# Row sums of the exponentials on VectorE instead of ScalarE's accumulator, all layer remainders on VectorE, and a new order of units

**Trace summary.** The page is one execution under the profiler, slowest core; times in us unless marked ns, Lnnn a source line. Parts: engine busy times, 40 slices in busy tenths (PEclk is TensorE's granted clock), DMA queues, the critical chain, the costliest instruction groups (busy, mean ns, idle before and its releaser), DMA issues.

```text
span 1479.8 us, 30278 instructions
## 1 busy us (share of the span) xinstructions
PE 1428.1 (97%) x10252; PEld 1211.6 (82%) x10252; DVE 1110.9 (75%) x2442; ACT 764.0 (52%) x2422; POOL 245.0 (17%) x225
## 2 busy tenths in 40 slices
PE   7998999999999999999999999999999999999896
PEld 6787887888888888888888888888888888878795
DVE  6575677777786777777777787777767877777787
ACT  6582274472835628265382744628265282744631
POOL 3212011021110201102021210211102011120110
PEclk9999999999999999999999999999999999999998
DMA  6111201101011020201102011010111202011000
GB/s 202 61 38 44 79 23 59 64 28 71 21 57 64 28 92 0 84 36 57 64 28 71 21 57 64 28 71 21 57 64 44 77 10 89 21 57 43 30 22 22
DMA packets 27397, 76.51 MB, mean 52 GB/s; under 512 B 2784, under 2 KB 15072, under 8 KB 27360
## 3 DMA queue, kind: packets, MB, share of 16 engines
q1 hardware_dynamic: 27360, 76.04, 14.8%
HBM read 51.65 MB, written 24.38 MB: 51 GB/s over the span
## 4 chain that ended last, share of the span: by engine, by line
PE 72%; DVE 9%; issue 8%; ACT 6%; POOL 3%; ACTq 0%; DMA 0%; DVEq 0%; POOLq 0%; SPq 0%
PE bank_n L1217 37%; PE bank_s L1217 11%; PE bank_u L1460 8%; PE bank_s L1364 4%; PE bank_n L1470 4%; PE bank_s L1357 2%; ACT pr L778 2%; PE bank_o L1377 2%; DVE xn L1061 1%; POOL xn L670 1%; DVE hT_hi L1128 1%; PE bank_o L1385 1%; POOL rs L677 1%; DVE pr L1029 1%; DVE nmax L1034 1%
## 5 line engine op out<-in xcount | busy, mean ns | idle before, releaser
L778 ACT ACTIVATE pr<-pr,nmax 128x128 f32<-128x128 f32 x768 | 297.4, 392 | 58.4 <-DVE nmax L1034 55.7
L1217 PE MATMUL bank_n<-hT_hi,w_hi 128*128 128x512 f32 (+1 forms) x576 | 234.8, 408 | 12.7 <-DVE nT_lo L1072 7.0
L1217 PE MATMUL bank_n<-hT_hi,w_lo 128*128 128x512 f32 (+1 forms) x576 | 224.9, 390 | 0.0
L1217 PE MATMUL bank_n<-hT_lo,w_hi 128*128 128x512 f32 (+1 forms) x576 | 224.8, 390 | 0.0
L1072 DVE TENSOR_TENSOR nT_lo<-bank_n,nT_hi 128x512 fp32r<-128x512 f32 x180 | 123.8, 688 | 91.3 <-ACT nT_hi L808 91.0
L808 ACT ACTIVATE nT_hi<-bank_n 128x512 fp32r<-128x512 f32 x180 | 106.4, 593 | 149.1 <-PE bank_n L1217 146.9
L1029 DVE SCALAR_TENSOR_TENSOR pr<-bank_s,bias 128x512 f32<-128x512 f32 x192 | 131.5, 685 | 60.6 <-PE bank_s L1357 54.5
L1217 PEld LDWEIGHTS bank_n<-hT_hi,w_hi 128*128 128x128 f32 x576 | 108.8, 189 | 51.2 <-DVE nT_lo L1072 10.5
L778 ACT ACTIVATION_READ_ACCUMULATOR pr<-pr,nmax 128x1 f32 x768 | 146.2, 190 | 0.0
L670 POOL TENSOR_TENSOR xn<-xn,oT 128x512 f32<-128x512 f32 x48 | 61.9, 1290 | 495.2 <-DVE oT L1043 495.2
L1034 DVE TENSOR_REDUCE nmax<-pr 128x4 f32<-128x512 f32 x192 | 131.8, 686 | 6.6
(11 more groups left out here) (197 smaller groups left out, 3201.1 us busy)
## 6 DMA issues: line engine op xcount, KB each, us to landing
xn<-xn_in SPq DMA_DIRECT2D x16, 768.0 KB, 5.0
cs<-xT_in SPq DMA_DIRECT2D x15, 768.0 KB, 4.4
out_dram<-xn SPq DMA_DIRECT2D x15, 768.0 KB, 4.1
pr<-out_dram SPq DMA_DIRECT2D x15, 768.0 KB, 4.3
out_dram<-cs SPq DMA_DIRECT2D x15, 768.0 KB, 4.2
adj<-adj_in SPq DMA_DIRECT2D x16, 256.0 KB, 2.9
adjT<-adjT_in SPq DMA_DIRECT2D x16, 256.0 KB, 2.6
hl<-wl_in SPq DMA_DIRECT2D x2, 576.0 KB, 4.7
```

The lines of the kernel that those rows point to most:

```text
L778: last = eng.activation(pr[:, q % 3, b, :], pr[:, q % 3, b, :], ACT.Exp, bias=nmax[:, q % 3, b:b + 1], accum_out=rsum[:, c, b, j:j + 1])
L1217: last = eng.matmul(out, a(c), b(c), start=(c == 0 and n == 0), stop=(c == DC - 1 and n == 2))
```

**Timings so far.**

| | before |
|---|---|
| time, median of 3 | 1481.36 us (1480.36 to 1483.7) |
| the profiled execution's own time | 1481.52 us |
| its span in the trace | 1479.8 us |
| TensorE matmuls busy | 1428.1 us (97%) |
| VectorE busy | 1110.9 us (75%) |
| ScalarE busy | 764.0 us (52%) |
| GpSimd busy | 245.0 us (17%) |
| TensorE on the chain that ended last | 72% |

**Computes.**

```python
q, k, v = (split_heads(x @ W + b) for W, b in ((Wq, bq), (Wk, bk), (Wv, bv)))
scores = q @ k.T / sqrt(32) + beta * adj
scores = where(adj > 0, scores, -9e15)
probs = softmax(scores, axis=-1)
x = layernorm(x + merge_heads(probs @ v))

h = x
for l in range(2):
    u_left = h @ (h @ W_left[l].T).T / sqrt(384)
    u_right = h @ (h @ W_right[l].T).T / sqrt(384)
    u = u_left * triu(adj) + u_right * triu(adj, 1).T
    e = exp(u) * adj
    attention = e / (e.sum(axis=2, keepdims=True) + 1e-10)
    ctx = attention @ (h @ W_lin[l].T + b_lin[l])
    h = relu((ctx - mean) / (std(ddof=1) + 1e-3) * a[l] + b[l])
x = layernorm(x + h)
```

**Patch.** The four exponentials of a head no longer write row sums through ScalarE's accumulator. Instead, VectorE has a new unit Q that sums the head's 128x512 exponentials in one reduction, over all four graphs at once. Unit O, which takes the reciprocal, now waits for these sums, and so does everything that overwrites a slot of `pr` (unit S three heads later, unit W, and the load of x1 in the groups after the first).

The remainder of the first 128 rows of the second layer's input was taken on GpSimd (the other two on VectorE); now VectorE takes all three. The lists of units of all engines are written anew. In the middle list of TensorE, for example, the projections (1, A, 0) to (1, A, 2) of the next group stand farther ahead, among the last transpositions of the attention.

```diff
                 elif u[0] == "Q":
...
                     for b in range(GB):
                         last = eng.activation(pr[:, q % 3, b, :], pr[:, q % 3, b, :], ACT.Exp,
-                                              bias=nmax[:, q % 3, b:b + 1], accum_out=rsum[:, c, b, j:j + 1])
+                                              bias=nmax[:, q % 3, b:b + 1])
                     last.then_inc(exp_ok, 1)
...
                     if some(n := g * NQ + q - 2):
                         eng.wait_ge(pt_mm, n)
+                        eng.wait_ge(rsum_ok, n)
...
+                elif u[0] == "Q":
+
+                    q = u[1]
+                    c, j = divmod(q, HPC)
+                    eng.wait_ge(exp_ok, g * NQ + q + 1)
+                    eng.tensor_reduce(rsum[:, c, :, j], pr[:, q % 3, :, :], AX.X, ALU.add).then_inc(rsum_ok, 1)
                 elif u[0] == "O":
 
                     c = u[1]
-                    eng.wait_ge(exp_ok, g * NQ + HPC * (c + 1))
+                    eng.wait_ge(rsum_ok, g * NQ + HPC * (c + 1))
                     eng.reciprocal(rden[:, c % 2, :], rsum[:, c, :, :].rearrange("p b j -> p (b j)")).then_inc(rden_ok, 1)
...
-                elif u == ("W", 0):
-
-                    eng.wait_ge(h1_hi_ok, h * DC + 1)
-                    eng.tensor_tensor(hT_lo[:, 0, :], x_pr[:, 0, :], hT_hi[:, 0, :].bitcast(F32),
-                                      ALU.subtract).then_inc(h1_lo0_ok, 1)
...
                     eng.tensor_copy(hT_hi[:, c, :], x_pr[:, c, :]).then_inc(h1_hi_ok, 1)
-                    if c > 0:
-                        eng.wait_ge(h1_hi_ok, h * DC + c + 1)
-                        eng.tensor_tensor(hT_lo[:, c, :], x_pr[:, c, :], hT_hi[:, c, :].bitcast(F32),
-                                          ALU.subtract).then_inc(h1_lo12_ok, 1)
+                    eng.wait_ge(h1_hi_ok, h * DC + c + 1)
+                    eng.tensor_tensor(hT_lo[:, c, :], x_pr[:, c, :], hT_hi[:, c, :].bitcast(F32),
+                                      ALU.subtract).then_inc(h1_lo_ok, 1)
```

More of the change, by code:

```diff
@@ L393, in graph_blocks @@
         oT_ok = sem("oT_ok")
+        rsum_ok = sem("rsum_ok")
         on_mm = sem("on_mm")
@@ L428, in graph_blocks @@
         h1_hi_ok = sem("h1_hi_ok")
-        h1_lo0_ok = sem("h1_lo0_ok")
-        h1_lo12_ok = sem("h1_lo12_ok")
+        h1_lo_ok = sem("h1_lo_ok")
         fa_ok = sem("fa_ok")
@@ L443, in graph_blocks @@
             for n in ("n_mm", "n_hi", "n_lo", "hl_mm", "hl_sb", "u_mm", "u_sb", "ut", "ue", "e"))
-        half_c_mm, half_c_sb, half_st, half_mv, half_sc, half_sd, half_y, half_yT, half_h1, half_h1_hi, half_h1_lo0, half_h1_lo12 = (
+        half_c_mm, half_c_sb, half_st, half_mv, half_sc, half_sd, half_y, half_yT, half_h1, half_h1_hi, half_h1_lo = (
             [sem(f"half_{n}{p}") for p in range(2)]
-            for n in ("c_mm", "c_sb", "st", "mv", "sc", "sd", "y", "yT", "h1", "h1_hi", "h1_lo0", "h1_lo12"))
+            for n in ("c_mm", "c_sb", "st", "mv", "sc", "sd", "y", "yT", "h1", "h1_hi", "h1_lo"))
         half_fa, half_fb, half_res, half_stf, half_mvf, half_vef, half_rsf, half_out = (
@@ L542, in load_x1 @@
                 if isinstance(h, int) and h == 0:
-                    eng.wait_ge(h1_lo0_ok, h + 1)
-                    eng.wait_ge(h1_lo12_ok, (h + 1) * 2)
+                    eng.wait_ge(h1_lo_ok, (h + 1) * DC)
                 else:
                     eng.wait_ge(pt_mm, (h + 2) * NQ)
+                    alone(eng)
+                    eng.wait_ge(rsum_ok, (h + 2) * NQ)
                     alone(eng)
@@ L625, in half_unit @@
                 graphs = slice(2 * p, 2 * p + 2)
-                if u == ("w", p, 0):
-                    cols = cols_of(p)
-                    eng.wait_ge(half_h1_hi[p], 1)
-                    eng.tensor_tensor(hT_lo[:, 0, cols], x_pr[:, 0, cols], hT_hi[:, 0, cols].bitcast(F32),
-                                      ALU.subtract).then_inc(half_h1_lo0[p], 1)
-                elif u == ("f", p, 5):
+                if u == ("f", p, 5):
                     eng.wait_ge(half_vef[p], 1)
@@ L644, in unit @@
                 h = g
-                if u[0] in "ywf":
+                if u[0] in "yf":
                     half_unit(u)
@@ L742, in half_unit @@
                     eng.wait_ge(pt_mm, G * NQ)
+                    eng.wait_ge(rsum_ok, G * NQ)
                     eng.wait_ge(res1_ok, h * GB)
@@ L832, in unit @@
                     eng.wait_ge(pt_mm, 2 * NQ if isinstance(h, int) and h == 0 else (h + 1) * NQ)
+                    eng.wait_ge(rsum_ok, 2 * NQ if isinstance(h, int) and h == 0 else (h + 1) * NQ)
                     if some(n := h * GB):
@@ L925, in half_unit @@
                     eng.tensor_copy(hT_hi[:, c, cols], x_pr[:, c, cols]).then_inc(half_h1_hi[p], 1)
-                    if c > 0:
-                        eng.wait_ge(half_h1_hi[p], c + 1)
-                        eng.tensor_tensor(hT_lo[:, c, cols], x_pr[:, c, cols], hT_hi[:, c, cols].bitcast(F32),
-                                          ALU.subtract).then_inc(half_h1_lo12[p], 1)
+                    eng.wait_ge(half_h1_hi[p], c + 1)
+                    eng.tensor_tensor(hT_lo[:, c, cols], x_pr[:, c, cols], hT_hi[:, c, cols].bitcast(F32),
+                                      ALU.subtract).then_inc(half_h1_lo[p], 1)
                 elif u[0] == "f":
@@ L1022, in unit @@
                         eng.wait_ge(pt_mm, n)
+                        eng.wait_ge(rsum_ok, n)
                     if q < 3 and not (isinstance(g, int) and g < 2):
-                        if q == 0:
-                            eng.wait_ge(h1_lo0_ok, g)
-                        else:
-                            eng.wait_ge(h1_lo12_ok, (g - 1) * 2 + q)
+                        eng.wait_ge(h1_lo_ok, (g - 1) * DC + q + 1)
                     eng.wait_ge(bias_ok, g + 1)
@@ L1242, in layer_input @@
                             eng.wait_ge(x1T_lo_ok, h * DC + c + 1)
-                        elif c == 0:
-                            eng.wait_ge(half_h1_lo0[p], 1)
                         else:
-                            eng.wait_ge(half_h1_lo12[p], c)
+                            eng.wait_ge(half_h1_lo[p], c + 1)
                     cols = slice(m * P, (m + 1) * P)
@@ L1421, in layer_input @@
                             eng.wait_ge(x1T_lo_ok, h * DC + c + 1)
-                        elif c == 0:
-                            eng.wait_ge(h1_lo0_ok, h + 1)
                         else:
-                            eng.wait_ge(h1_lo12_ok, h * 2 + c)
+                            eng.wait_ge(h1_lo_ok, h * DC + c + 1)
                     cols = slice(m * P, (m + 1) * P)
```

**Outcome.** Run time went down by 1.1%.

The changed kernel took 1466.18 us (median of 4 runs, 1465.2 to 1467.23), the kernel before 1481.73 us beside it; the ratio is 0.9893, with a 95% interval of 0.9877 to 0.9908. That is 15.6 us faster. The profiled span fell from 1479.8 to 1463.5 us, by 16.3 us.

What follows compares the result with a forecast made beforehand. TensorE was taken to bound the kernel; of at most 7.0 + 4.2 = 11.2 us of waits, 5 to 6 us would go and about 1 us be lost, net about 5 us: 1476.5 us, 8 in 10 between 1466 and 1488 us.

Steps and rivals of the forecast that it cites:

- TensorE bounds the kernel, and ScalarE's slack matters only through TensorE's waits: Where the change acts, TensorE is busy nine tenths or more in nearly every slice; hardly any removed ScalarE work sets the end.
- the wait for `nT_lo` is the loop's only regular one: TensorE in the loop: its only regular wait is for nT_lo, 7.0 us over 13 waits.
- an exponential unit falls from 2.33 to 1.57 us: ScalarE, per head: dropping the accumulator reads saves 0.76 us, 146.2 us in all, and relieves waits for exponentials and copies.
- the waits which quicker exponentials can take away are at most 11.2 us, of which about half will go: TensorE's waits for nT_lo, 7.0 us, plus transpositions' waits for exponentials, 4.2 us; 5 to 6 us of these expected gone.
- About 1 us lost behind VectorE: New waits behind in-order VectorE, where the sums hold back pr slots and reciprocals, cost about 1 us.
- 17 us if it gets too dense: Attention stretch: VectorE work 0.69 us late once or twice in each of 16 groups, giving 1493 us; slower by over 0.2%: 0.25.
- 1255 us: VectorE's busy time, from 1110.9 us, with 192 reductions of about 132 us and GpSimd's remainders added; 85% of the span.
- No term in the sum for the remainders that moved from GpSimd to VectorE: Remainders moved from GpSimd were counted in VectorE's busy time only, with no gain or loss of their own.

**Why the prediction was right in direction and too small in size.**

The forecast was a gain of about 5 us; 15.6 us were measured (1481.73 to 1466.18 us), at the lower edge of the stated range, 1466 to 1488 us.

**What made the kernel faster.** ScalarE's exponential units got shorter, and new lists of work turned that into more gain while hiding the new sums. Four kernels without sums on VectorE, with and without accumulators in the old and the new lists, show it (all beside the same kernel before, about 1482.7 us):

| | accumulators | no accumulators, no sums |
|---|---|---|
| old lists | 1482.98 us (the kernel before), turn 89.50 us | 1471.92 us, turn 88.98 us |
| new lists | 1503.02 us, turn 90.75 us | 1466.43 us, turn 88.53 us |

A turn is the time from one group to the next in the loop, which runs 13 times; it is read from start to start of the same transposition.

Dropping the accumulators gains 11.1 us in the old lists and 36.6 us in the new. The new lists lose 20.0 us with accumulators and gain 5.5 us without. The real change, new lists with the sums on VectorE, took 1466.18 us. The two main parts are therefore not terms of a sum. The main cause is the relief of ScalarE: of the two it is the only one that gains alone, 11.1 us, and without it the new lists lose. Of these 11.1 us the loop has 13 x 0.52 = 6.8; once ScalarE is relieved, the new lists take 13 x 0.45 = 5.9 us more off the loop. So in the loop itself the two steps, in this order, gain about as much.

Outside the loop a part of the gain goes with TensorE's clock, which the prediction did not touch. In the profiled execution before it was granted at 0.50 (1.2 GHz) for 20.4 us ahead of the last matmul, in that of the changed kernel for 6.8 us; in the closing it fell to 0.50 within a wait of TensorE of 4.39 us before, and stayed at 1.00 through one of 1.81 us now. The mean granted clock was 0.989 to 0.991 in the executions before and 0.993 or 0.994 in those of the changed kernel, so the difference goes with the kernels and not with one execution. The opening and closing gained 3.4 us in the profiles; what of that is the clock stays open.

**That TensorE bounds the kernel, and ScalarE's slack matters only through TensorE's waits,** was right. In the loop 0.99 us per turn were gained. The largest piece, 0.78 us, came at the place where the next product waited for the remainder `nT_lo` of the product before it.

**That the wait for `nT_lo` is the loop's only regular one** was wrong. TensorE also waited 13 times, 3.8 us in total, for ScalarE's context copies `cs`, and at that place about 0.5 us per turn of distance are gone in the changed kernel.

**That an exponential unit falls from 2.33 to 1.57 us** was wrong. That added up the durations of instructions that overlap. Measured from start to start, four exponentials went from 1.54 us (4 x 0.386) to 1.17 us (4 x 0.293). The relief was half of what was stated, 0.37 us, and it still gained more than was forecast.

**That the waits which quicker exponentials can take away are at most 11.2 us, of which about half will go,** is the step that failed: 5 to 6 us stood where 15.6 us were gained. It was no bound. With the accumulators dropped (a constant in place of the sums) and nothing else changed, the kernel gained 11.1 us, although the wait for `nT_lo` went only from 7.0 to 2.6 us and the transpositions' wait for exponentials from 4.2 to 2.9 us. Two things were left out. A wait in the profile starts at the modelled end of the last matmul: the stop listed as 0.55 us stretched the distance between two starts from 0.40 to 1.18 us, that is by 0.78 us, and in the changed kernel TensorE's "busy" time fell by 8.4 us for the same matmuls. And other waits that ScalarE feeds, such as the one for the context copies `cs` (3.8 us before, 2.5 us with the accumulators dropped), were not in the sum. The new lists then added 5.5 us, for which the prediction had no term of its own.

**About 1 us lost behind VectorE, 17 us if it gets too dense.** The sums cost nothing in the new lists (1466.18 us with them, 1466.43 us without), and VectorE came to 1216.1 us and not to 1255 us, since its neighbouring instructions overlap. But a loss behind VectorE came all the same, from the new order: the transpositions of the normed attention result `xn` now stand too early, and take 1.64 instead of 0.89 us, 0.75 us in each turn or some 10 us in the loop, with and without the sums. Other gains of the new lists outweigh it. The danger of the sums was real and larger than said. In the old lists, with each sum just ahead of the scaling of scores three heads later, the same 192 reductions cost 93.9 us, while VectorE was busy for only 1222.4 of 1564.0 us. So the busy share does not decide. The scalings stood behind the sum and then waited for its semaphore, 25.2 us over 116 times against 0.2 us once in the changed kernel. Since all lists differ between the two, that this neighbourhood is the whole difference is argued, not shown.

**No term in the sum for the remainders that moved from GpSimd to VectorE.** That was right as far as the runs can tell: with the first remainder back on GpSimd the changed kernel took 1467.48 us, and its turn 88.50 us against 88.51 us.

What stays open: how the 5.5 us of the new lists divide among their many moves. One piece is the place of the copy `nT_hi` ahead of the exponentials. Alone, in the old lists with accumulators, it gained only 2.9 us (1480.09 us, ratio 0.9982), because the exponentials behind it then came late.

**What to carry to other kernels.**

To price the removal of a small instruction between others on ScalarE, take the distance from start to start, not its duration. To price a stall of TensorE, compare the distance between the starts of the two matmuls with the same pair elsewhere; here the list showed 0.55 of 0.78 us at one place and 0.38 of 0.75 us at another. The same reductions on an in-order engine with idle time cost nothing in one set of lists and 0.49 us each, of a duration of 0.68 us, in another; so judge such a move together with its list, and test the move and the list apart and together. Where a loop repeats itself to a few hundredths of a microsecond, compare its turns first: what differs outside them can be the clock.

**What the hardware showed that was not expected.**

Exponentials of 128x128 float32 in a row start every 293 ns without an accumulator and every 386 ns with one, at the same 392 ns for one, though the accumulator read is listed with 190 ns: the accumulator costs the overlap of neighbours, 93 ns. A reduction along the free axis over a 128x512 tile into 128x4 took 679 ns as a sum and 686 ns as a maximum, so one instruction on VectorE sums what cost ScalarE 4 x 93 = 372 ns. The move nearly doubles the engine time of the sums, and paid because TensorE's next work hung on ScalarE.

In the closing of the kernel before TensorE's granted clock fell to 0.50 within a wait of 4.39 us and stood there for 6.8 us, and products of 256 columns started 0.21 to 0.36 us apart; in the changed kernel it stayed at 1.00 through a wait of 1.81 us, with most starts 0.12 us apart.
